# Gate and up chunks one by one ahead of the attention's steps, and token 1024's share as a column of the product with q's mean

### Which function is being tuned?

```python
xn = layernorm(x)                       # x: [32, 2048, 1024]
q, k, v = xn @ Wq + bq, xn @ Wk + bk, xn @ Wv + bv     # 16 heads of 64
qf, kf, vf = rfft(q), rfft(k), rfft(v)  # over the tokens: 1025 frequencies
idx = top_k(abs(qf).mean(-1), 64)       # a list for each batch element and head
score = (qf[idx].real * kf[idx].real).sum(-1) / (sqrt(64) + 1e-8)
attn = softmax(score)
out_f = broadcast(qf.mean over frequencies)            # complex
out_f[idx] = attn * vf[idx].real
attn_out = irfft(out_f, n=2048) @ Wo + bo
gate, up = xn @ (w_gate / 127).T, xn @ (w_up / 127).T  # int32 weights, 3072 hidden
ffn_out = (silu(gate) * up) @ (w_down / 127).T
y = x + attn_out + ffn_out
```

### What does the change do?

Three things move. The chunks of the first half that stand between the attention's steps are 14 instead of 11: chunk 0 goes ahead of the energies, one chunk stands ahead of `st`, `at` and `vt` each, and chunk 13 between `vt` and the products with Wo; the products with q's mean (`wq`) and the inverse transform of its imaginary part (`cm`) come later, between and behind the `y` tiles. The share of token 1024 is no longer 16 products of the odd-frequency weights with the finished `ysel`, but two narrow sums (`ou`) ahead of Wo, put in as column 33 of `w48`, so that `wq` yields it as one more row. And down waits for the last chunks of the hidden features only where it reads them. A second transposed row of chosen frequencies is made ahead (`xs`).

```diff
@@ -105,7 +105,7 @@
     xl[48] = 1.0 / SC ** 2
-    xl[64, 128] = 1.0
+    xl[33, 128] = 1.0
     sel = np.zeros((128, 2))
...
@@ -166,40 +172,36 @@
             p.fill("xt", b, c)
+        chunks(b, 0, 1)
         p.fill("ea", b)
         p.fill("eb", b)
-        for hc in range(0, 6):
-            p.fill("g", b, 0, hc)
-            p.fill("u", b, 0, hc)
+        chunks(b, 1, 7)
         p.fill("ix", b)
         p.fill("um", b)
-        for hc in range(6, 9):
-            p.fill("g", b, 0, hc)
-            p.fill("u", b, 0, hc)
+        chunks(b, 7, 10)
         p.fill("xs", b, 0)
+        p.fill("xs", b, 1)
         for i in range(8):
-            if i < 7:
-                p.fill("xs", b, i + 1)
+            if i < 6:
+                p.fill("xs", b, i + 2)
             p.fill("kv", b, i, reads=2)
+        chunks(b, 10, 11)
         p.fill("st", b)
-        for hc in range(9, 10):
-            p.fill("g", b, 0, hc)
-            p.fill("u", b, 0, hc)
+        chunks(b, 11, 12)
         p.fill("at", b)
-        for hc in range(10, 11):
-            p.fill("g", b, 0, hc)
-            p.fill("u", b, 0, hc)
+        chunks(b, 12, 13)
+        p.fill("vt", b)
+        p.fill("ou", b)
+        chunks(b, 13, 14)
+        for i in range(4):
+            p.fill("y", b, i)
         p.fill("wq", b)
+        for i in range(4, 8):
+            p.fill("y", b, i)
         p.fill("cm", b)
-        p.fill("vt", b)
-        for i in range(8):
-            p.fill("y", b, i)
-        p.fill("co", b)
         for r in range(8):
             p.fill("oc", b, r)
-        for hc in range(11, 24):
-            p.fill("g", b, 0, hc)
-            p.fill("u", b, 0, hc)
+        chunks(b, 14, 24)
         for i in range(8):
...
@@ -279,7 +281,9 @@
     idx_p = E(nc.sbuf_tensor("idx_p", [128, 8], U32))
-    oddw = E(nc.sbuf_tensor("oddw", [128, 8], BF16))
+    odd2 = E(nc.sbuf_tensor("odd2", [128, 8, 2], BF16))
+    ones = E(nc.sbuf_tensor("ones", [128, 128], BF16))
+    qm_odd = E(nc.sbuf_tensor("qm_odd", [128, 8], F32))
     s_p = E(nc.sbuf_tensor("s_p", [128, 8], F32))
...
@@ -516,6 +520,8 @@
             for hc in range(24):
+                if i == 0 and hc >= 22:
+                    read_out("u", b, j, hc)
                 for eta in range(2):
...
@@ -579,14 +585,15 @@
                 spectrum_rows(b, c)
-            energies(b)
 
...
                 t.wait_ge(xnT_ld, 16 * ((b - 1) * 16 + 8))
-            for hc in range(6):
+            gate_up(b, 0, 0)
+            energies(b)
+            for hc in range(1, 7):
                 gate_up(b, 0, hc)
...
@@ -598,31 +605,62 @@
             m.then_inc(full[u.slot], 1)
-            for hc in range(6, 9):
+            for hc in range(7, 10):
                 gate_up(b, 0, hc)
...
             chosen_turned(b, 0)
+            chosen_turned(b, 1)
             for i in range(8):
-                if i < 7:
-                    chosen_turned(b, i + 1)
+                if i < 6:
+                    chosen_turned(b, i + 2)
                 chosen_qkv(b, i)
+            gate_up(b, 0, 10)
             read_out("kv", b, 7)
...
             t.transpose(pw[u.slot][0:8, 0:128], s_p[:], identf[:]).then_inc(full[u.slot], 1)
-            gate_up(b, 0, 9)
+            gate_up(b, 0, 11)
             t.wait_ge(attn_done, b + 1)
...
             t.transpose(pw[u.slot][:, 0:8], s_h, identf[0:8, 0:8]).then_inc(full[u.slot], 1)
-            gate_up(b, 0, 10)
+            gate_up(b, 0, 12)
+
+            t.wait_ge(v_scaled, b + 1)
+            u = begin("vt", b)
+            for i in range(8):
+                m = t.transpose(pwb[u.slot][:, i * 128:(i + 1) * 128], v_sel[:, i, :], identb[:])
+            m.then_inc(full[u.slot], 1)
+            u = begin("ou", b)
+            for i in range(8):
+                t.matmul(pw[u.slot][:, 2 * i:2 * i + 2], v_sel[:, i, :], odd2[:, i, :],
+                         start=True, stop=True)
+            t.matmul(pw[u.slot][:, 16:32], ones[:], odd2[:].rearrange("p i a -> p (i a)"),
+                     start=True, stop=True).then_inc(full[u.slot], 1)
+            gate_up(b, 0, 13)
+
+            def through_wo(i):
+
+                u = begin("y", b, i)
+                for eta in range(2):
+                    m = t.matmul(pw[u.slot][:, HALF[eta]], at_t[:, i, :], wo[:, i, HALF[eta]],
+                                 start=True, stop=True)
+                m.then_inc(full[u.slot], 1)
 
             t.wait_ge(wo_ld, 16 * (b + 1))
+            read_out("vt", b)
+            for i in range(4):
+                through_wo(i)
+
+
             t.wait_ge(w48_done, b + 1)
+            read_out("ou", b)
             u = begin("wq", b)
...
                 for eta in range(2):
-                    m = t.matmul(pw[u.slot][0:33, HALF[eta]], w48[:, c, 0:33],
+                    m = t.matmul(pw[u.slot][0:34, HALF[eta]], w48[:, c, 0:34],
                                  wo[:, c, HALF[eta]], start=(c == 0), stop=(c == 7))
             m.then_inc(full[u.slot], 1)
+            for i in range(4, 8):
+                through_wo(i)
 
...
@@ -635,49 +673,23 @@
 
-            t.wait_ge(v_scaled, b + 1)
-            u = begin("vt", b)
-            for i in range(8):
-                m = t.transpose(pwb[u.slot][:, i * 128:(i + 1) * 128], v_sel[:, i, :], identb[:])
-            m.then_inc(full[u.slot], 1)
-            read_out("vt", b)
-            for i in range(8):
-                u = begin("y", b, i)
-                for eta in range(2):
-                    m = t.matmul(pw[u.slot][:, HALF[eta]], at_t[:, i, :], wo[:, i, HALF[eta]],
-                                 start=True, stop=True)
-                m.then_inc(full[u.slot], 1)
-
-            read_out("ix", b)
-            read_out("y", b, 5)
-            read_out("y", b, 6)
-            u = begin("co", b)
-            for i in range(8):
-                if i == 7:
-                    read_out("y", b, 7)
-                for eta in range(2):
-                    m = t.matmul(pw[u.slot][64:65, HALF[eta]], oddw[:, i:i + 1],
-                                 ysel[i][:, HALF[eta]], start=(i == 0), stop=(i == 7),
-                                 tile_position=(0, 64))
-            m.then_inc(full[u.slot], 1)
-
             t.wait_ge(tsel_ld, 16 * 8 * (b + 1))
...
                 for i in range(8):
+                    if r == 0:
+                        read_out("y", b, i)
                     for eta in range(2):
...
                 m.then_inc(full[u.slot], 1)
-            for hc in range(11, 24):
+            for hc in range(14, 24):
                 gate_up(b, 0, hc)
...
             read_out("wq", b)
-            read_out("co", b)
-            read_out("u", b, 0, 23)
             for i in range(8):
...
@@ -686,7 +698,6 @@
                 gate_up(b, 1, hc)
-            read_out("u", b, 1, 23)
             for i in range(8):
...
@@ -819,6 +830,7 @@
 
+            gate_times_up(0, 0)
             read_out("eb", b)
...
@@ -826,7 +838,7 @@
                 if it % 2:
-                    gate_times_up(0, it // 2)
+                    gate_times_up(0, 1 + it // 2)
             then(v.tensor_copy(idx_f[:], idx_u[:]))
...
@@ -834,17 +846,19 @@
                 .then_inc(um_done, 1)
-            gate_times_up(0, 4)
             gate_times_up(0, 5)
+            gate_times_up(0, 6)
 
...
             v.tensor_copy(idx_p[:], idx_pf[:]).then_inc(idx_done, 1)
-            v.tensor_scalar(out=oddw[:], in0=idx_pf[:], scalar1=512.0, scalar2=-4.0 / L,
-                            op0=ALU.is_lt, op1=ALU.mult).then_inc(free[u.slot], 1)
-            for hc in range(6, 9):
+            for a, p in enumerate((slice(0, 64), slice(64, 128))):
+                m = v.tensor_scalar(out=odd2[p, :, a], in0=idx_pf[p, :], scalar1=512.0,
+                                    scalar2=-4.0 / L, op0=ALU.is_lt, op1=ALU.mult)
+            m.then_inc(free[u.slot], 1)
+            for hc in range(7, 10):
                 gate_times_up(0, hc)
...
@@ -857,6 +871,7 @@
                 m.then_inc(free[u.slot], 1)
+            gate_times_up(0, 10)
 
...
@@ -864,24 +879,35 @@
                 .then_inc(free[u.slot], 1)
-            gate_times_up(0, 9)
             v.wait_ge(exp_done, b + 1)
...
                 .then_inc(attn_done, 1)
+            gate_times_up(0, 11)
             u = filled("at", b)
...
                 .then_inc(v_scaled, 1)
-            gate_times_up(0, 10)
+            gate_times_up(0, 12)
             u = filled("vt", b)
...
             m.then_inc(free[u.slot], 1)
+
+            u = filled("ou", b)
+            sums = pw[u.slot][:, 0:32].rearrange("p (g i a) -> p g i a", g=2, a=2)
+            halves = tuple(enumerate((slice(0, 64), slice(64, 128))))
+            for a, p in halves:
+                m = v.tensor_mul(qm_odd[p, :], qm[p, 0, :], sums[p, 1, :, a])
+            then(m)
+            for a, p in halves:
+                m = v.tensor_sub(w48[p, :, 33], sums[p, 0, :, a], qm_odd[p, :])
+            m.then_inc(free[u.slot], 1)
+            gate_times_up(0, 13)
```

(55 more changed lines are left out.)

### What does the profiler show before the change?

How to read it: one execution, slowest core, us unless ns; L and a number is a source line. 1 busy time by engine, 2 the same in 40 slices (tenths; PEclk the granted TensorE clock), 3 DMA queues, 4 the chain that set the end, 5 groups by cost and what they waited for, 6 DMA issues and landing times.

```text
span 2916.6 us, 33762 instructions; the slowest of 8 cores (2868.4 to 2916.6 us)
## 1 busy us (share of the span) xinstructions
PE 2639.4 (90%) x13116; PEld 1253.6 (43%) x13116; DVE 979.4 (34%) x1444; ACT 566.4 (19%) x640; POOL 185.3 (6%) x368
## 2 busy tenths in 40 slices
PE   2870879999999989999999989999999998999999
PEld 1530424444445444444445444444445543444444
DVE  6560121236324622125423532124523452112112
ACT  4320221013103231003202322102200422100110
POOL 4000200002000020002100020001100011000000
PEclk9995889999999999999999999999999999999999
DMA  5999484338346152237447143224635335222212
GB/s 165 151 105 170 114 165 133 134 134 220 97 126 151 55 184 94 94 107 199 153 117 178 44 140 141 93 101 156 193 109 165 78 98 184 81 100 83 80 63 97
DMA packets 162707, 368.32 MB, mean 126 GB/s; under 512 B 67446, under 2 KB 67574, under 8 KB 161398
## 3 DMA queue, kind: packets, MB, share of 16 engines
q1 hardware_dynamic: 138934, 274.91, 32.2%
q0 software_dynamic: 7488, 45.11, 9.7%
q10 hardware_dynamic: 16128, 46.14, 4.0%
HBM read 311.59 MB, written 90.45 MB: 138 GB/s over the span
## 4 chain that ended last, share of the span: by engine, by line
PE 83%; DVE 6%; another core or an unknown queue 5%; DMA 2%; issue 2%; ACT 1%; POOL 0%; SPq 0%; DVEq 0%; ACTq 0%; POOLq 0%
PE pw L511 41%; PE pw L520 23%; PE pw L671 4%; PE pw L457 4%; PE pw L445 3%; PE pw L496 1%; DMA rW<-Wo_s 1%; PE pw L449 1%; DVE idx_u L825 1%; DVE rN L826 1%; DVE max L824 1%; PE pw L523 1%; DVE rH L818 1%; PE pw L563 1%
## 5 line engine op out<-in xcount | busy, mean ns | idle before, releaser
L511 PE MATMUL pw<-xnT,rS 128*128 128x512 bf16 x6144 | 1344.3, 381 | 97.1 <-DMA rS<-gu_s 91.0
L511 PEld LDWEIGHTS pw<-xnT,rS 128*128 128x128 bf16 x6144 | 602.3, 98 | 832.3 <-issue 119.2
L520 PE MATMUL pw<-rW,rH 128*128 128x512 bf16 x3072 | 673.5, 379 | 12.7 <-DVE rH L818 12.7
L818 DVE TENSOR_TENSOR rH<-pw,rH 128x1024 bf16<-128x1024 f32 x192 | 235.0, 1224 | 908.9 <-PE pw L511 815.2
L1033 ACT ACTIVATE rH<-pw 128x1024 bf16<-128x1024 f32 x192 | 196.6, 1024 | 1423.0 <-PE pw L511 1332.7
L520 PEld LDWEIGHTS pw<-rW,rH 128*128 128x128 bf16 x3072 | 299.9, 98 | 377.1 <-issue 16.4
L935 DVE SCALAR_TENSOR_TENSOR rN<-pw,rN 128x1024 f32<-128x1024 f32 x64 | 78.3, 1224 | 547.9 <-PE pw L523 547.9
L457 PE MATMUL pw<-rH,rW 128*128 128x512 bf16 x512 | 116.9, 381 | 2.4 <-issue 2.4
L445 PE MATMUL pw<-rH,rW 128*128 128x342 bf16 x512 | 114.6, 311 | 4.0 <-ACT rH L992 3.5
L671 PE MATMUL pw<-rF 128*128 128x512 bf16 x512 | 111.2, 379 | 0.0
L992 ACT CAST rH<-pw 128x768 bf16<-128x768 f32 x32 | 25.3, 800 | 348.8 <-DVE rN L940 281.2
(11 more groups left out here) (169 smaller groups left out, 1548.1 us busy)
## 6 DMA issues: line engine op xcount, KB each, us to landing
rS<-gu_s SPq DMA_DIRECT2D x192, 512.0 KB, 3.7
rN<-x SPq DMA_DIRECT2D x112, 512.0 KB, 3.7
out<-rN ACTq DMA_DIRECT2D x64, 512.0 KB, 2.7
rW<-wd_s SPq DMA_DIRECT2D x12, 2048.0 KB, 15.4
rW<-W_s SPq DMA_DIRECT2D x24, 768.0 KB, 17.8
gu_s<-gu POOLq DMA_DIRECT2D x24, 512.0 KB, 12.3
xn_s<-rN ACTq DMA_DIRECT2D x48, 256.0 KB, 2.1
rH<-x SPq DMA_DIRECT2D x16, 512.0 KB, 6.9
```

Of the source, the lines that this page charges most:

```text
L511: m = t.matmul(pw[u.slot][:, HALF[eta]], gw[buf][:, g, dc, :], xnT[:, dc, at:at + 512], start=(dc == 0), stop=(dc == 7))
L520: t.matmul(pw[u.slot][:, HALF[eta]], hT[:, hc, i * 128:(i + 1) * 128], wd[:, hc, HALF[eta]], start=(hc == 0), stop=False)
L818: v.tensor_mul(hT[:, hc, :], pw[u.slot][:, :], hT[:, hc, :]) \
```

### How long did it take before?

| | |
|---|---|
| time, median of 3 runs | 2912.46 us (2892.1 to 2914.31) |
| profiled execution: time, span | 2918.18 us, 2916.6 us (cores 2868.4 to 2916.6) |
| busy: TensorE, VectorE, ScalarE, GpSimd | 90%, 34%, 19%, 6% of the span |
| chain that ended last | TensorE 83%, VectorE 6%, another core or an unknown queue 5%, DMA 2%, issue 2%, ScalarE 1% |
| all products of gate and up (L511) | 6144 products, 1344.3 us |
| mean granted clock of TensorE, slowest core | 0.971 of full speed |
| TensorE, products of attention with Wo (L647), waited for `at_t` | 7.0 us in 4 times |
| TensorE, transpose of the scores (L611), waited | 4.2 us for VectorE and 1.4 us for ScalarE, 4 times in all |

### What was predicted before the run?

TensorE was taken to bound the kernel, with 83% of the chain that ended last. The terms 14 + 19 + 6 + 11 + 14 + 13 + 8 - 6 = 79 us off 2912 gave 2834 us, range 2808 to 2872.

### What happened to the run time?

New time over old: 0.9691, so faster.

| | before | changed |
|---|---|---|
| time, median of 4 runs of each | 2907.58 us | 2820.55 us |
| ratio, with 95% interval | | 0.9691 (0.9613 to 0.977) |
| span of the cores in the profiled execution, median (slowest) | 2882.8 us (2916.6) | 2785.0 us (2808.1) |
| TensorE busy, slowest core | 2639.4 us (90%) | 2608.8 us (93%) |
| mean granted clock of TensorE, slowest core | 0.971 | 0.979 |

The change made the kernel about 3.1% faster, 87 us by the medians and 90 by the ratio; the forecast was 2834 us, 2808 to 2872. Some executions of any of these kernels have one die at a lower clock and take longer: such runs, one of the four changed ones among them (3065.4 us), are not in the ratios, and where a profile had such a die the cores of the other are read.

The account below looks back on a forecast made before the run.

Parts of the forecast that it names:

- the smaller work: Token 1024's products give way to small ones, 14 us off; down no longer waits for the last VectorE product, 13 off.
- The wait ahead of the energies: TensorE's 20.7 us wait before the energies, covered by a chunk of about 7 us; some 14 us gained after the first batch.
- the search for the 64 frequencies starts later: The top-64 search starts some 2.4 us later, and an additional chunk hides that.
- The clock: The chunk after the softmax wait, 9.21 us against about 7; less idling should give back some 8 us.
- The softmax: TensorE's 27.1 us wait for the softmax gets a second chunk ahead; 2 us a batch left, 19 gained.
- the feared other side: ScalarE's standstill moves with weight loads and grows; 20 us more in each of four batches eats the 79; slower 0.02.
- Wo and what comes: Two more chunks cover half of Wo's 12.1 us, 6 off; waits for evacuations around the wider product add 6.

### Why was the prediction right, and where its terms were off?

**The main cause.** The kernel became faster because chunks of gate and up now run while TensorE used to wait for the other engines between the steps of the attention. With all chunks put back at their old places, and token 1024's column and the rest of the change kept, the time was 0.9973 of the kernel before (0.9915 to 1.0031); with the whole change it was 0.9691 (0.9613 to 0.977). A chunk is the gate and up products of 128 hidden features for half of the tokens, some 7 us of TensorE. So without the new places nothing that can be told from zero is left of the gain at the slowest core, which sets the time. At the median core of the runs in these ratios the kernel before took 2880.9 us, with the chunks put back 2862.4 and with the whole change 2790.4: there the places are worth some 72 us and the smaller work some 18. TensorE's waits say the same: on the slowest core of each execution the one ahead of the energies went from 20.7 us to none, the softmax's from 27.1 to 0.3, down's from 12.7 to none.

**The wait ahead of the energies: right in kind, too small.** TensorE waits there for ScalarE's roots before it sums the absolute values over the heads. The forecast took 14 us for it, the 4.7 us of the wait in three batches. The section from the projections to the chosen rows shortened by 7.3 us a batch, 22 in all. The missing part is the clock behind the wait: the 24 products of the energies follow it, and while TensorE had stood still for 4.7 us they ran at 427 to 434 ns each, without it at 308. With chunk 0 alone put back the section grew from 7.3 to 14.3 to 14.5 us; with 18 useless products in the wait it fell to 12.0 to 12.3. That the search for the 64 frequencies starts later was indeed hidden.

**The clock: the term that was sized wrong.** The forecast gave 8 us for fewer stretches at the low clock, read off one chunk that took 9.21 us behind the softmax's wait (it takes 7.07 now). It did not see that the energies are such a stretch as well. TensorE's busy time fell by 30.6 us from one slowest core to the other; of that about 4 x (3.61 - 0.23) = 13.5 us is the smaller work for token 1024, and the rest, some 17, is the same work at a higher clock, twice what was forecast. On the energies alone it is 11.0 us, from 35.1 to 24.1 in the four batches. The Trainium skill ("TensorE: Matmul & The Clock Gate", Part 1, on the clock gate) says that a gate sets TensorE's clock to 1.2 or 2.4 GHz by how busy the engine has been recently. The traces of the two kernels agree: the granted clock is 0.5 or 1.0 of full speed and nothing else, and the energies' products start, three at a time, every 0.85 us behind the wait and every 0.44 us behind a chunk.

**The softmax: right, for a reason that holds on more than one core.** The forecast took 19 of the 27.1 us and left 2 a batch. All of it went. But 27.1 us was the slowest core's figure, where ScalarE stood still for 11.05 us ahead of its silu; on cores 0 to 3 the wait was 9.6 us in four batches, 2.4 each, which is the chain through the softmax alone. With one chunk instead of two in that place the softmax's wait came back with 9.6 us on cores 0 to 3, and with 10.9 to 14.4 us on cores 4 to 7, where ScalarE stood still; on core 4 another 5.7 us came back at the scores, and the section grew by 5.6 us a batch. So the second chunk pays twice: it covers the chain on every core, and the standing still of another engine on those that have it. The section from the chosen rows to the end of the inverse transform took 48.4 to 55.7 us before, by core and batch, in batches 2 to 4, and 39.3 to 40.5 now.

**ScalarE's standing still, the feared other side, stayed and cost next to nothing.** It is 7.70 us in the second batch of the changed kernel's slowest core, where it was 11.05, and TensorE does not wait for it. In the changed kernel's profile it stands on cores 0 to 3 (29.0 to 52.2 us in all ahead of silus) and not on cores 4 to 7; yet the section from the chosen rows to the end of the inverse transform is within 1.2 us the same on all eight in batches 2 to 4. It did not grow by the 20 us a batch that would have eaten the gain.

**The smaller work: right in each place, nearly nothing alone.** The products for token 1024 fell from 3.61 us to 0.23 a batch, 13.5 us in all against 14 forecast with their wait, and of the eight places where down begins, two in a batch, seven gave 1.8 us each, 13 us where 13 was forecast for all eight. Yet with the chunks at their old places these together did not make the kernel faster beyond the uncertainty. The slowest core sets the time, and on some cores TensorE then waited up to 8.9 and 11.8 us a batch ahead of the scores' transpose, because ScalarE stood still ahead of the copy that the scores are made from, and up to 30.0 us for Wo. A saving that all cores share (18 us at the median core) can be hidden by a standstill that only some have.

**Wo and what comes: about right.** The wait for Wo fell from 12.1 to 9.6 us on the slowest cores, where half was forecast to go; the waits around the wider product are 3.5 and 1.8 us in all, 6 forecast.

**Not forecast: the first batch gives some back.** Between the inverse transform and the end of the first half it takes 93.4 us at the median core, where the other batches take 86.3 and the kernel before took 88.1. On six of the eight cores TensorE waits there 2.1 to 9.2 us, ahead of its first chunk, for ScalarE's copy of a tile of the inverse transform. On the slowest core it waits 4.8 us for VectorE's copy of such a tile, still within the inverse transform. Both copies need a buffer back whose store has to land first: on the slowest core the longest of these stores landed after 19.2 us (12.3 at worst before). That stretch now comes earlier; that the casts of the down weights, which run then, are what slows the store was not tried.

That the sum of 79 us came as near to the 87 measured is in part luck. The clock was taken 9 us too small and the softmax 8; against that, the wait for Wo gave 2.5 us where 6 were taken, and the first batch lost some 5. And the transform, the projections and the first batch ahead of its chosen rows were some 12 us shorter at the median core, which is no more than the cores of one execution differ there.

### What carries over to other kernels?

Price a wait of TensorE with the products that follow it: the same products in the same form, compared by mean duration behind a wait and without one, show what the clock adds, here half of the wait again. Independent work that is already in the kernel is best laid one piece to each wait, and two pieces where another engine also stands still now and then, for then the section takes the same time on all cores. Read a wait on several cores before sizing it: 27.1 us on the slowest was 9.6 us on others.

### What did the hardware show that was not expected?

More work made a section faster: 18 useless products of 128x512 in a wait of 4.7 us shortened the section around it by 2.2 us a batch, since the 24 products behind ran at the high clock: the longer of them took 308 ns each instead of 427.

ScalarE stands still longer than its input explains. On the slowest core of the kernel before it did so for 11.05 us ahead of a silu; on core 0 of the same execution it waited 4.77 us at that place, for TensorE, so some 6 us came on top. With the chunks at their old places it stood still for 8.23 us ahead of a copy whose input had been ready for 7.35 us, and TensorE's wait further on, for which the profile names no releaser, was the consequence. In the profile of the kernel before this is on cores 4 to 7 and in that of the changed kernel on cores 0 to 3, so it does not belong to one die. In the stretch of 11.05 us the transfers moved 337 GB/s on average, with the loads of Wo and of two thirds of the down weights. These were all the queues with packets in it (packets, MB, share of the time of 16 engines):

```profile
q1 hardware_dynamic: 1164, 2.36, 52.3%
q0 software_dynamic: 620, 2.02, 43.3%
```

The queues that bring instructions are not among them, so the trace shows no load of instructions in that stretch. Whether the loads of the weights cause the standstill in another way was not tried and stays open.
